# Four graph layers in one kernel: turning the attention weights by VectorE blocks and strip DMAs in place of TensorE transposes

## The chip, the cores and the metric

One Trainium2 chip, one of its cores. The metric is the device time of one execution in microseconds (us), the median over several runs.

## The reference, cut to what is computed

`x` has 2708 rows of 512 numbers and `adj` is a 2708 x 2708 matrix of weights, most of them zero; both are float32. Each of four layers computes an update of `x` from `x` and `adj` and then normalises the sum:

```python
x = layernorm(x + L0(x)); x = layernorm(x + L1(x)); x = layernorm(x + L2(x)); x = layernorm(x + L3(x))

L0: dis = (adj.sum(1) + 1e-8) ** -0.5
    (dis[:, None] * adj * dis[None, :]) @ x @ W.T + b
L1: softmax((x @ W_Q) @ (x @ W_K).T * adj / sqrt(512)) @ (x @ W_V)
L2: softmax((x @ Wq.T + bq) @ (x @ Wk.T + bk).T / sqrt(512) + adj + adj) @ (x @ Wv.T + bv)
L3: deg = max(number of non-zeros of each row of adj, 1)
    relu(((adj + I) / deg + I) @ x @ W + b)
```

## The kernel before, in words

The 2708 rows are cut into 22 tiles of 128 rows; the last tile has 20. Float32 precision on TensorE is had by splitting each operand into two float16 halves (high and low) and adding three products, high x high, high x low and low x high. So each product of 512 columns over 512 inner numbers is 12 matmuls of 128x512. The 20 rows of the last tile are copied to partitions 32 and 64, so that there one matmul does the three products.

**Start.** The weights are loaded and multiplied together where they can be (`W_Q W_K^T` and its like, "jobs" on TensorE), scaled, split and stored in DRAM (lines 896, 433). A first pass over `adj` (`first_pass`, line 313) brings one tile of rows at a time into the two halves of `arow`; VectorE sums it (`sum_row`, line 854) and ScalarE sums its magnitudes (`sum_abs`, line 686). From the degrees of all tiles `degree_factors` (line 912) makes the factors of layer 0, and no aggregation of layer 0 starts before them.

**Each layer, first stage.** GpSimd copies a tile of `x` (kept as rows in SBUF, `xrow`) to a staging buffer (line 446). TensorE turns it by four float32 transposes against an identity matrix (`turn_x`, line 539), ScalarE and VectorE write the high and low halves into `xT` (lines 722, 955), and TensorE multiplies it by the layer's weights (`project`, line 553) into `v16`, which stays in SBUF. Every projection has its turn of the next tile ahead of it.

**Each layer, second stage** (`rows` of each engine, 22 tiles). The matmul of line 592 (`use_group`) needs the weights of a tile of rows turned: `adj` in layers 0 and 3, the exponentials of the scores in layers 1 and 2. TensorE turns them in six groups of at most four 128x128 float32 transposes (`turn_group`, line 571, 22 transposes a tile) into two PSUM banks; ScalarE writes the high half (line 751) and VectorE the low half (lines 984, 991) of the group to one of four ring slots `pT`; TensorE uses the slot (64 matmuls a tile). In layer 0 the halves are also stored to DRAM (`keep_turned`, line 367), and layer 3 loads them whole (`load_turned`, line 380) and turns nothing.

In layers 1 and 2 the order on TensorE for tile t is: the scores of tile t+1 in six chunks of 512 columns (line 619, 60 matmuls of 512 columns and 12 of 148), after the third chunk the query of tile t+2 (line 602, 48 matmuls of 128 columns), two turned groups of tile t among the last chunks, and then six times "turn a group, use a group". VectorE takes each chunk out of one of three PSUM banks (lines 1021, 1023), finds its maximum (line 1028), at the end the row's maximum (lines 1036 to 1052), and between them it does the low halves, the low half of the query (lines 1001 to 1008) and the update and layer norm of tile t-1 (`update`, line 1057; `normalise`, line 1098). ScalarE does the exponentials of tile t+1 (line 769) when the last turned group of tile t is read.

The last tile of a layer turns the first two tiles of `x` for the next layer among its last groups.

**SyncE** issues nearly all DMAs in order, each behind its own wait: loads of `adj` (line 347), stores of the turned `adj`, weights, and the output.

Of the kernel before, what the change touches and what calls it, by code (L numbers as in the profile page):

```python
# [47 lines left out]
def blocks(g):  # L71

    return range(4 * g, min(4 * g + 4, TILES))
# [8 lines left out]
def over_tiles(engine, body, first=0, end=TILES):  # L82

    for t in range(first, FIRST):
        body(t, t % 2)
    with engine.Fori(FIRST, LAST - 1, 2) as t:
        body(t, 0)
        body(t + 1, 1)
    for t in range(LAST, end):
        body(t, t % 2)  # L90


def graph_layers(nc, x, adj, w0, b0, wq1, wk1, wv1, wq2, bq2, wk2, bk2, wv2, bv2, w3, b3, out):
    split_dram = nc.dram_tensor("split_weights", [6, P, 2 * KD * D], F16, kind="Internal").ap()
    turned_dram = nc.dram_tensor("turned_adjacency", [TILES, P, 2, NP], F16, kind="Internal").ap()
    V0, V1, V2, V3, M1, M2 = range(6)
    LAYERS = range(4)
# [3 lines left out]
    with ctx:  # L101
# [3 lines left out]
        def sem(name):  # L105
            return ctx.enter_context(nc.semaphore(name))


        xrow = sb("xrow", [P, TILES, D])
# [3 lines left out]

        turned = arow[:, :, :].rearrange("p s n -> p (s n)").bitcast(F16).rearrange("p (s h n) -> p s h n", s=2, h=2)
        pT = sb("pT", [P, RING, 2, 512], F16)
        qT = sb("qT", [P, 2, 2, KD, P], F16)
        w16 = sb("w16", [P, 2, KD, D], F16)
        m16 = sb("m16", [P, 2, 2, KD, D], F16)

        junk = m16[:, 1, :, :, :].rearrange("p h k n -> p (h k n)").bitcast(BF16)[:, 0:N]  # L120
        colsum = sb("colsum", [P, 2 * KD])
# [4 lines left out]

        x_stage = [qT[:, s, :, :, :].rearrange("p h k n -> p (h k n)").bitcast(F32) for s in range(2)]
        ident = sb("ident", [P, P])
        bcol = sb("bcol", [P, 2, KD])

        bk_wide = pT[:, 0, :, :].rearrange("p h n -> p (h n)").bitcast(F32).rearrange("p (k n) -> p k n", k=KD)
        ones = sb("ones", [P, P])
# [3 lines left out]
        scale = sb("scale", [P, 8])  # L136
        inv = sb("inv", [P, 8])
        xmax = sb("xmax", [P, 4])
        amax0 = sb("amax0", [P, 3])
        bound0 = sb("bound0", [P, 3])  # L140
        scale0 = sb("scale0", [P, 3])
        inv0 = sb("inv0", [P, 3])
        vq = sb("vq", [P, KD + 1])
        deg = sb("deg", [P, TILES])
        rabs = sb("rabs", [P, TILES])
        dis = sb("dis", [P, TILES])
        count = sb("count", [P, TILES])
        invdeg = sb("invdeg", [P, TILES])
        kz = sb("kz", [P, TILES])
        kout = sb("kout", [P, TILES])  # L150
        kself = sb("kself", [P, TILES])
        tmp = sb("tmp", [P, TILES])
# [9 lines left out]


        whole = [xT[:, :, :, :].rearrange("p h k n -> p (h k n)").bitcast(F32),
                 v16[:, :, :, :].rearrange("p t h n -> p (t h n)").bitcast(F32),
                 m16[:, 0, :, :, :].rearrange("p h k n -> p (h k n)").bitcast(F32)]


        SPLIT_ORDER = (M2, M1, V1, V2, V3, V0)
        split_at = [pT[:, :, :, :].rearrange("p r h n -> p (r h n)").rearrange("p (h n) -> p h n", h=2),  # L170
                    w16[:, :, :, :].rearrange("p h k n -> p h (k n)")]


        SUM_AFTER_SPLIT = (0, 1, 2, 3, 4, 5)
        TILES_SPLIT = 2 + len(SUM_AFTER_SPLIT)
        X_PARTS = 4
        x_part = [range(TILES * i // X_PARTS, TILES * (i + 1) // X_PARTS) for i in range(X_PARTS)]

        def projected_by(t):

            return (t + 1 - TILES_SPLIT) * (TILES - 2) // (TILES - TILES_SPLIT)

        def v_whole(t):

            if t < TILES - 2:
                return v16[:, t + 2, :, :].rearrange("p h n -> p (h n)").bitcast(F32)
            return m16[:, 0, t - (TILES - 2), :, :].rearrange("p k n -> p (k n)").bitcast(F32)[:, 0:D]
# [7 lines left out]

        WQ1, WK1, WV2T, WK1T, WQ2, WK2, W0, W0T, WV1, WV2, W3 = range(11)
        M2_SLOT, WQ1T, M1_SLOT = WK1, WQ2, WK2
        final = [W0T, WV1, WV2T, W3, M1_SLOT, M2_SLOT]


        bank = [ctx.enter_context(nc.psum_tensor(f"bank{i}", [P, 512], F32)) for i in range(8)]
        score_bank, turn_bank, out_bank, q_bank = bank[0:3], bank[3:5], bank[5:7], bank[7]
# [4 lines left out]
        x_in = sem("x_in")  # L207
        a0_in = [sem(f"a0_in{i}") for i in range(2)]
        pads_zero = sem("pads_zero")
# [4 lines left out]
        job_taken = sem("job_taken")  # L214
        bounds_set = sem("bounds_set")
        bounds_all = sem("bounds_all")
        dve_step = sem("dve_step")
        centred = sem("centred")
        scales_set = sem("scales_set")
        tail_split = sem("tail_split")  # L220
        group_kept = [sem(f"group_kept{r}") for r in range(RING)]
        split_hi = sem("split_hi")
        split_lo = sem("split_lo")
        split_stored = [sem(f"split_stored{i}") for i in range(2)]
# [4 lines left out]
        x_scale_set = sem("x_scale_set")  # L229
        factors_set = sem("factors_set")  # L230
        out_stored = sem("out_stored")
        w16_in = [None] + [sem(f"L{l}_w16_in") for l in (1, 2, 3)]
        m16_in = [None] + [sem(f"L{l}_m16_in") for l in (1, 2)]
        parts_in_m16 = [None, (M1,), (M2,)]


        class Layer:
            def __init__(self, l):
                def named(what):
                    return sem(f"L{l}_{what}")  # L240
                self.x_staged = named("x_staged")
                self.x_turned = named("x_turned")
                self.xT_hi = named("xT_hi")
                self.xT_lo = named("xT_lo")
                self.v_ready = named("v_ready")
                self.v_hi = named("v_hi")
                self.v_lo = named("v_lo")
                self.a_in = [[named(f"a_in{s}{h}") for h in range(2)] for s in range(2)]
                self.group_turned = named("group_turned")
                self.group_hi = named("group_hi")  # L250
                self.group_lo = named("group_lo")
                self.last_lo = named("last_lo")
                self.group_used = named("group_used")
                self.out_taken = named("out_taken")
                self.norm_step = named("norm_step")
                self.var_ready = named("var_ready")
                self.rstd_ready = named("rstd_ready")
                self.row_done = named("row_done")
                if is_attention[l]:
                    self.q_ready = named("q_ready")  # L260
                    self.q_hi = named("q_hi")
                    self.q_lo = named("q_lo")
                    self.q_step = named("q_step")
                    self.scores_ready = named("scores_ready")
                    self.scores_taken = named("scores_taken")
                    self.max_step = named("max_step")
                    self.rowmax_ready = named("rowmax_ready")
                    self.exps_done = named("exps_done")
                    self.probs_ready = named("probs_ready")
                else:  # L270
                    self.tail_copied = named("tail_copied")
                if l == 0:
                    self.v_kept = named("v_kept")
                    self.counted = named("counted")
        L = [Layer(l) for l in LAYERS]

        block = ctx.enter_context(nc.Block())

        tail_start = (TILES - 1) * P

        def copy_tail_columns(s):

            return nc.scalar.activation(
                arow[:, s, tail_start + 32:tail_start + 96].rearrange("p (c n) -> p c n", c=2)[:, :, 0:TAIL],
                arow[:, s:s + 1, tail_start:N].broadcast_to([P, 2, TAIL]), ACT.Copy)

        def cols3(ap):
            return ap.rearrange("p (k n) -> p k n", k=KD)


        @block.sync
        def _(sp):
            sp.dma_start(bcol[:, 0, :], bq2.rearrange("(k p) -> p k", p=P), allow_slow_non_contiguous=True).then_inc(small_in, 16)
            sp.dma_start(bcol[:, 1, :], bk2.rearrange("(k p) -> p k", p=P), allow_slow_non_contiguous=True).then_inc(small_in, 16)
            for i, b in enumerate((b0, bv2, b3)):
                sp.dma_start(bias[:, i, :], b.partition_broadcast(P)).then_inc(small_in, 16)
            for i, w in ((WK1, wk1), (WQ2, wq2), (WK2, wk2), (WV2, wv2), (W0, w0), (WQ1, wq1), (WV1, wv1), (W3, w3)):
                sp.dma_start(slot3(i), w.rearrange("(k p) n -> p k n", p=P)).then_inc(w_in[i], 16)

            for t in range(2):  # L300
                sp.dma_start(arow[:, t, 0:N], adj[t * P:(t + 1) * P, :]).then_inc(a0_in[t], 16)

            sp.wait_ge(pads_zero, 3)
            sp.dma_start(xrow[:, 0:TILES - 1, :],
                         x[0:N - TAIL, :].rearrange("(t p) n -> p t n", p=P)).then_inc(x_in, 16)
            for p0 in TAIL_COPIES:
                sp.dma_start(xrow[p0:p0 + TAIL, TILES - 1, :], x[N - TAIL:N, :]).then_inc(x_in, 16)

# [16 lines left out]
            for l in LAYERS:  # L325
# [79 lines left out]
                else:  # L405

                    for t in range(4):
                        load_turned(t, t % 2)
# [803 lines left out]
```

## Time and profile before

| | us |
|---|---|
| median of 3 runs | 2518.69 |
| lowest and highest | 2517.01, 2520.45 |
| the profiled execution | 2522.46 |
| span of its trace | 2520.3 |
| mean granted clock of TensorE | 0.984 |

The profiled execution is 2522.46 us as a run, of which the trace covers 2520.3 us from the first to the last instruction.

### The profile page before, as it was taken

Reading aid. Unit: us, or ns where it says so; the run is one execution under the profiler, and the core shown is the slowest. Engines: PE = TensorE matmul, PEld = TensorE weight load, DVE = VectorE, ACT = ScalarE, POOL = GpSimd, SP = SyncE. Lnnn points to the kernel's source line nnn. Section 1 sums busy time; section 2 is a strip of 40 time slices with the busy share of each in tenths; the row PEclk is TensorE's granted clock in tenths of the full one; section 3 lists DMA queues with packets and bytes.
Section 4 is the critical chain, followed back from the end, with each engine's and each line's share of the span. In section 5 each row is a group of like instructions: output and inputs, shape, how many; then the busy total and the mean of one; then the engine's idle time right before and its main releaser. Section 6 shows DMA issues by size and latency. Waiting matters only on the chain.

```text
span 2520.3 us, 37993 instructions
## 1 busy us (share of the span) xinstructions
PE 2423.3 (96%) x13948; PEld 1308.2 (52%) x13948; DVE 1247.0 (49%) x2254; ACT 594.2 (24%) x943; POOL 111.1 (4%) x193
## 2 busy tenths in 40 slices
PE   7197999999999999999999999999999999999998
PEld 4043555555555555555555555555555555544443
DVE  3886666664444444444444445555555554433323
ACT  2584222223222212222223222222222222300000
POOL 0110000002000000000001000000000000100000
PEclk9598999999999999999999999999999999999999
DMA  8674555541111111111111011111111111023332
GB/s 301 251 262 136 177 168 170 173 145 63 40 45 44 42 37 44 44 38 38 44 49 45 17 45 45 44 44 37 42 44 44 33 42 57 0 87 121 132 111 95
DMA packets 73917, 214.01 MB, mean 85 GB/s; under 512 B 6810, under 2 KB 40602, under 8 KB 67026
## 3 DMA queue, kind: packets, MB, share of 16 engines
q1 hardware_dynamic: 73150, 208.12, 24.8%
q0 software_dynamic: 720, 5.24, 0.5%
q8 instruction: 32, 0.52, 0.1%
q14 instruction: 15, 0.12, 0.0%
HBM read 170.83 MB, written 42.51 MB: 85 GB/s over the span
## 4 chain that ended last, share of the span: by engine, by line
PE 79%; issue 13%; DVE 4%; DMA 2%; ACT 0%; POOL 0%; SPq 0%; POOLq 0%; DVEq 0%
PE bank L592 36%; PE bank L619 24%; PE bank L571 6%; PE bank L553 6%; PE bank L602 5%; DMA arow<-in_adj 2%; DVE deg L856 2%; PE bank L501 1%; PE bank L539 1%; DMA v<-in_L_gnn_Wk 1%; DVE v L967 0%; DVE xmax L905 0%; PE bank L494 0%; DVE w L896 0%; DVE pT L896 0%
## 5 line engine op out<-in xcount | busy, mean ns | idle before, releaser
L592 PE MATMUL bank<-v,pT 128*128 128x512 f16 x4224 | 966.3, 380 | 3.6 <-DVE v L967 2.1
L592 PEld LDWEIGHTS bank<-v,pT 128*128 128x128 f16 x4224 | 413.7, 98 | 434.0 <-issue 3.3
L619 PE MATMUL bank<-xT,qT 128*128 128x512 f16 (+1 forms) x3168 | 631.1, 354 | 0.5 <-DVE qT L1005 0.5
L619 PEld LDWEIGHTS bank<-xT,qT 128*128 128x128 f16 x3168 | 293.2, 98 | 293.4 <-DVE qT L1005 1.0
L592 PE MATMUL bank<-v,arow 128*128 128x512 f16 x1408 | 304.1, 379 | 0.0
L984 DVE SCALAR_TENSOR_TENSOR pT<-bank,pT 128x512 f16<-128x512 f32 (+1 forms) x264 | 169.5, 642 | 223.8 <-ACT pT L751 223.8
L751 ACT ACTIVATE pT<-bank 128x512 f16<-128x512 f32 (+1 forms) x264 | 148.2, 561 | 555.2 <-PE bank L571 555.2
L553 PE MATMUL bank<-w,xT 128*128 128x512 f16 x1056 | 244.4, 382 | 9.5 <-DVE xT L955 9.0
L571 PE MATMUL bank<-ident,arow 128*128 128x128 f32 x1452 | 224.1, 273 | 11.7 <-DVE pT L984 10.8
L592 PEld LDWEIGHTS bank<-v,arow 128*128 128x128 f16 x1408 | 137.8, 98 | 166.1
L571 PEld LDWEIGHTS bank<-ident,arow 128*128 128x128 f32 x1452 | 180.8, 141 | 80.5 <-DVE pT L984 11.3
L1021 DVE TENSOR_TENSOR arow<-bank,arow 128x512 f32<-128x512 f32 x132 | 82.7, 626 | 205.9 <-PE bank L619 205.9
L1023 DVE SCALAR_TENSOR_TENSOR arow<-arow,const,bank 128x512 f32<-128x512 f32 x132 | 89.7, 680 | 160.3 <-PE bank L619 158.9
L553 PEld LDWEIGHTS bank<-w,xT 128*128 (+1 forms) x1056 | 103.6, 98 | 119.1 <-issue 12.1
L1028 DVE TENSOR_REDUCE cmax<-arow 128x1 f32<-128x512 f32 (+1 forms) x264 | 158.4, 614 | 0.0
L984 DVE SCALAR_TENSOR_TENSOR pT<-bank,scale,pT 128x512 f16<-128x512 f32 x132 | 93.0, 705 | 120.8 <-ACT pT L751 120.7
L751 ACT ACTIVATE pT<-bank,scale 128x512 f16<-128x512 f32 x132 | 85.9, 651 | 266.7 <-PE bank L571 257.4
L452 POOL TENSOR_TENSOR rstd<-vareps,mhalf 128x1 f32<-128x1 f32 x88 | 48.4, 550 | 2072.4 <-DVE vareps L1093 2072.4
L602 PEld LDWEIGHTS bank<-xT,m 128*128 128x128 f16 x2112 | 121.6, 98 | 10.4
L602 PE MATMUL bank<-xT,m 128*128 (+1 forms) x2112 | 125.1, 219 | 0.0
L769 ACT ACTIVATE arow<-arow,negmax,const 128x2708 f32<-128x2708 f32 x44 | 115.9, 2634 | 15.5 <-DVE negmax L1052 8.1
L1083 DVE TENSOR_TENSOR upd<-v 128x512 f32 (+1 forms) x22 | 15.2, 693 | 183.5 <-PE bank L592 183.5
(129 smaller groups left out, 1224.3 us busy)
## 6 DMA issues: line engine op xcount, KB each, us to landing
arow<-in_adj SPq DMA_DIRECT2D x63, 768.0 KB, 4.2
arow<-in_adj SPq DMA_DIRECT2D x63, 586.0 KB, 3.8
arow<-turned_adjacency SPq DMA_DIRECT2D x22, 1408.0 KB, 6.2
arow<-in_adj SPq DMA_DIRECT2D x21, 1354.0 KB, 6.5
turned_adjacency<-pT SPq DMA_DIRECT2D x110, 256.0 KB, 2.5
xrow<-in_x SPq DMA_DIRECT2D x1, 5376.0 KB
out_x<-xrow SPq DMA_DIRECT2D x21, 256.0 KB
split_weights<-pT POOLq DMA_DIRECT2D x3, 1024.0 KB, 4.1
```

The source lines that it names most:

```text
L553: last = nc.tensor.matmul(out_bank[s][:, :], xT[:, xh, k, bass.ds(t * P, P)], w16[:, wh, k, :], start=(n == 0), stop=(n == 3 * KD - 1))
L571: last = nc.tensor.transpose(b[:, n * P:(n + 1) * P], arow[:, s, k * P:(k + 1) * P], ident[:, :])
L592: last = nc.tensor.matmul(out_bank[s][:, :], left, v16[:, k, vh, :], start=(k == 0 and ph + vh == 0), stop=(k == TILES - 1))
L602: last = nc.tensor.matmul(q_bank[:, j * P:(j + 1) * P], m16[:, part, mh, k, j * P:(j + 1) * P], right(xh, k), start=(n == 0), stop=(n == 3 ...
L619: last = nc.tensor.matmul(score_bank[c % 3][:, 0:w], qT[:, s, qh, k, :], xT[:, xh, k, 512 * c:512 * c + w], start=(n == 0), stop=(n == 3 * ...
L751: nc.scalar.activation(pT[:, r, 0, 0:w], turn_bank[g % 2][:, 0:w], ACT.Copy, scale=2.0 ** P_BITS if is_attention[l] else scale0[:, 1:2])\
L769: nc.scalar.activation(arow[:, s, 0:N], arow[:, s, 0:N], ACT.Exp, bias=negmax[:, s:s + 1], scale=const[:, 0:1], accum_out=rowsum[:, s:s + ...
L856: nc.vector.tensor_reduce(deg[:, t:t + 1] if isinstance(t, int) else deg[:, bass.ds(t, 1)], arow[:, s, 0:N], AX.X, ALU.add).then_inc(summe ...
L984: lo = nc.vector.scalar_tensor_tensor(pT[:, r, 1, 0:w], turn_bank[g % 2][:, 0:w], factor, pT[:, r, 0, 0:w], ALU.mult, ALU.subtract)
L1021: nc.vector.tensor_tensor(a, b, a, ALU.mult).then_inc(me.scores_taken, 1)
L1023: nc.vector.scalar_tensor_tensor(a, a, const[:, 1:2], b, ALU.mult, ALU.add)\
L1028: nc.vector.tensor_reduce(cmax[:, s, c:c + 1], arow[:, s, 512 * c:512 * c + width(c)], AX.X, ALU.max)\
```

## The change

- **Turning in layers 1 and 2** (`flip`, `move`, `split_hi_of`, `split_lo_of`). No transposes on TensorE. VectorE transposes the exponentials of a tile within 32x32 blocks into `blocks`. SyncE moves strips of 32 partitions, 16 DMAs of 22 x 32 float32 a partition (2,816 bytes), into `columns`, eight of them for each half of the tile's rows. ScalarE then writes the high half and VectorE the low half, each in two parts, into `pT`, which now holds two whole tiles. TensorE waits for the whole tile and then runs all 64 matmuls.
- **x between layers.** `xrow` is gone. After `normalise`, GpSimd stores the row tile to DRAM (`finish`) and later loads it back (`load_x`). VectorE transposes it in 32x32 blocks (`flip_x`), SyncE stores it by four DMAs so that it lies turned in DRAM (`store_turned`), and fetches it for the next layer into five slots in `blocks` (`fetch_turned`). ScalarE and VectorE split it (`x_hi`, `x_low`; the low half by four instructions). 13 of the 22 tiles are split ahead of the last `update` of the layer before. Layer 0's first `x` is still turned on TensorE.
- **Layer 0** still turns `adj` on TensorE, one tile ahead, in four PSUM banks, and stores each whole tile's halves; layer 3 loads them into `pT`.
- **The count of non-zeros** moves from layer 0 to layer 1 (`nonzero`). The dot product that layer 2's row maximum needs is taken in layer 1's `flip_x`.
- **Scores** have four PSUM banks, not three.
- **Start.** Every split weight has a place of its own. `x` arrives ahead of `adj`, is scaled by row on GpSimd and turned only after all six splits. The first pass over `adj` has six slots, of which four are free only when tiles 5, 10 and 20 of `x` are staged; tiles 2 to 21 of `adj` are summed after all of `x` is split. Seven projections are done among the turns of `x`.

The diff, cut to its core (`...` where lines are left out):

```diff
-                def turn_group(t, s, g):
-                    G = t * CHUNKS + g
-                    at_least(pe, me.group_lo, G - 1)
...
+            def flip(l, t, s):
+                n = (l - 1) * TILES + t
+                dve.wait_ge(exps_done, n + 1)
+                for h in range(2):
+                    at_least(dve, moved[h], n * MOVED)
+                dve.sem_inc(flip_taken, 1)
+                nc.vector.transpose(blocks[:, :, 0:TILES - 1, :].rearrange("p g k n -> p k g n"),
+                                    arow[:, s, 0:MAIN].rearrange("p (k g n) -> p k g n", g=GROUPS, n=SQ))
+                for c in range(len(TAIL_COPIES)):
+                    last = nc.vector.transpose(blocks[:, c, TILES - 1, :], arow[:, s, MAIN:MAIN + SQ])
+                last.then_inc(flipped, 1)
...
+            def move(l, t, s):
+                n = (l - 1) * TILES + t
+                sp.wait_ge(flipped, n + 1)
...
+                for h in range(2):
+                    at_least(sp, half_lo[h], n)
...
+                    for i in (2 * h, 2 * h + 1):
+                        for g in range(GROUPS):
+                            sp.dma_start(columns[g * SQ:(g + 1) * SQ, i, :, :],
+                                         blocks[i * SQ:(i + 1) * SQ, g, :, :]).then_inc(moved[h], 16)
...
+                def split_hi_of(t, s, l=l):
+                    at_least(act, used, l * TILES + t - 1)
+                    for h in range(2):
+                        act.wait_ge(moved[h], ((l - 1) * TILES + t + 1) * MOVED)
+                        nc.scalar.activation(half_of_pT(s, h), columns[:, 2 * h:2 * h + 2, :, :], ACT.Copy, scale=2.0 ** P_BITS)\
+                            .then_inc(half_hi[h], 1)
...
+                def split_lo_of(t, s, halves_=(0, 1), l=l):
+                    for h in halves_:
+                        dve.wait_ge(half_hi[h], (l - 1) * TILES + t + 1)
+                        for i in (2 * h, 2 * h + 1):
+                            rows_i = slice(i * SQ, (i + 1) * SQ)
+                            nc.vector.scalar_tensor_tensor(pT[:, s, TILES:BLOCKS, rows_i], columns[:, i, 0:TILES - 1, :], 2.0 ** P_BITS,
+                                                           pT[:, s, 0:TILES - 1, rows_i], ALU.mult, ALU.subtract)
```

TensorE's `rows`:

```diff
+                def rows(t, s, l=l):
+                    if is_attention[l] and not is_tail(t):
+                        for c in range(CHUNKS):
+                            scores(t + 1, 1 - s, c)
+                            if c == 2 and not (isinstance(t, int) and t >= LAST):
+                                query(t + 2)
+                    aggregate(t, s)
...
+                def aggregate(t, s, l=l):
...
+                    if is_attention[l]:
+                        for h in range(2):
+                            pe.wait_ge(half_lo[h], (l - 1) * TILES + t + 1)
...
+                def project(t, s, l=l):
+                    pe.wait_ge(x_lo_done, l * TILES + t + 1)
...
+                        pe.wait_ge(v_lo, l * TILES + max(t - 3, 0))
```

ScalarE's `rows`:

```diff
+                    if is_attention[l]:
+                        split_hi_of(t, s)
+                        if not last:
+                            query_hi(t + 2, s)
+                        if not is_tail(t):
+                            exps(t + 1, 1 - s)
```

VectorE's `rows`:

```diff
+                    if is_attention[l] and not is_tail(t):
+                        for c in range(CHUNKS):
+                            if c == 0 and not first:
+                                update(t - 1, 1 - s)
+                            take_scores(t + 1, 1 - s, c)
+                            if c == 2 and not last:
+                                query_low(t + 2, s)
+                            if c in (1, 2):
+                                split_lo_of(t, s, (c - 1,))
+                            if c:
+                                chunk_max(t + 1, 1 - s, c - 1)
+                            if not first:
+                                if c == 3:
+                                    normalise(t - 1, 1 - s)
+                                if c == 4:
+                                    flip_x(t - 1, 1 - s)
+                        chunk_max(t + 1, 1 - s, CHUNKS - 1)
+                        row_max(t + 1, 1 - s)
+                        flip(l, t + 1, 1 - s)
+                        if l == 1 and not last:
+                            nonzero(t + 2, s)
+                        return
+                    if is_attention[l]:
+                        update(t - 1, 1 - s)
+                        split_lo_of(t, s)
+                        normalise(t - 1, 1 - s)
+                        flip_x(t - 1, 1 - s)
+                        return
```

SyncE's first pass over `adj`, and its end of a layer:

```diff
+            def first_pass(t):
+                i = sum_slot_of(t)
+                if t >= SUM_SLOTS:
+                    before = TILES - 3 if is_tail(t) else t - SUM_SLOTS
+                    sp.wait_ge(summed_abs, before + 1)
+                    sp.wait_ge(summed, before + 1)
+                elif i >= 2:
+                    sp.wait_ge(x_staged, sum(X_FIRST[0:min(i, 4) - 1]))
...
+                if l < 3:
+                    for t in range(X_RING):
+                        fetch_turned(l + 1, t)
+                    if is_attention[l]:
+                        store_turned(l, TILES - 2, 0)
+                    for t in range(X_RING, TILES - 1):
+                        fetch_turned(l + 1, t)
+                    store_turned(l, TILES - 1, 1)
+                    fetch_turned(l + 1, TILES - 1)
```

VectorE's end of a layer:

```diff
+                if l < 3:
+                    for t in range(X_EARLY):
+                        x_low(t, l + 1)
+                update(TILES - 1, 1)
+                normalise(TILES - 1, 1)
...
+                def x_low(t, l=l):
+                    dve.wait_ge(x_hi_done, l * TILES + t + 1)
+                    for i in range(GROUPS):
+                        rows_i = slice(t * P + i * SQ, t * P + (i + 1) * SQ)
+                        last = nc.vector.scalar_tensor_tensor(xT[:, 1, :, rows_i], x_arrived(t)[:, i, :, :], 2.0 ** X_BITS,
+                                                              xT[:, 0, :, rows_i], ALU.mult, ALU.subtract)
```

## Rows read from the trace of the kernel before

**Rows 1.** The page: busy time of TensorE, and the chain that ended last by engine.

```profile
PE 2423.3 (96%) x13948; PEld 1308.2 (52%) x13948; DVE 1247.0 (49%) x2254; ACT 594.2 (24%) x943; POOL 111.1 (4%) x193
...
PE 79%; issue 13%; DVE 4%; DMA 2%; ACT 0%; POOL 0%; SPq 0%; POOLq 0%; DVEq 0%
```

**Rows 2.** Windows by stage: layer 0's rows, the rows of layers 1 and 2, layer 3's.

```profile
core 0: us, PE busy (x) PEld busy (x) DVE busy (x) ACT busy (x) POOL busy (x), PEclk, DMA share, GB/s
...
246.90:571.60 324.70, 324.70 (x1723) 177.19 (x1722) 203.24 (x300) 81.11 (x141) 13.32 (x24) 1.00 0.51 167
...
640.50:1356.20 715.70, 715.70 (x4493) 397.23 (x4492) 310.26 (x634) 151.29 (x222) 13.94 (x25) 1.00 0.14 45
...
1425.60:2141.30 715.70, 715.68 (x4492) 397.15 (x4493) 374.88 (x826) 162.22 (x285) 13.92 (x25) 1.00 0.14 44
...
2208.90:2520.00 311.10, 304.02 (x1409) 137.66 (x1407) 99.63 (x178) 0.60 (x1) 12.05 (x22) 0.99 0.32 111
```

**Rows 3.** The chain in order of time: the same scores of two neighbouring tiles.

```profile
689.68 7.77 PE bank L619 x36
...
722.30 7.77 PE bank L619 x36
```

**Rows 4.** Timeline of TensorE: start, us, line, count, in layers 1 and 2.

```profile
677.20 0.60 PE L571 MATMUL bank<-ident,arow 128*128 128x128 f32 x4
677.64 2.75 PE L592 MATMUL bank<-v,pT 128*128 128x512 f16 x12
680.23 0.60 PE L571 MATMUL bank<-ident,arow 128*128 128x128 f32 x4
...
1368.20 0.60 PE L539 MATMUL bank<-ident,qT 128*128 128x128 f32 x4
1368.64 2.75 PE L553 MATMUL bank<-w,xT 128*128 128x512 f16 x12
...
1482.41 2.84 PE L602 MATMUL bank<-xT,m 128*128 128x128 f16 x48
...
1485.09 2.75 PE L619 MATMUL bank<-xT,qT 128*128 128x512 f16 x12
```

**Rows 5.** Groups by line and shape: count, busy us, mean ns, idle before.

```profile
L1028 DVE TENSOR_REDUCE cmax<-arow 128x1 f32<-128x512 f32 x220 | 149.0, 677 | 0.0
...
L769 ACT ACTIVATE arow<-arow,negmax,const 128x2708 f32<-128x2708 f32 x44 | 115.9, 2634 | 15.5 <-DVE negmax L1052 8.1 <-DVE negmax L1039 7.4
...
L1148 DVE TENSOR_SCALAR_CACHE_REDUCE m<-arow 128x2708 bf16<-128x2708 f32 x22 | 65.2, 2964 | 0.0
...
L1001 DVE TENSOR_SCALAR upd<-bank,vq 128x128 f32<-128x128 f32 x88 | 24.8, 345 | 69.2 <-ACT qT L760 69.2
...
L896 DVE SCALAR_TENSOR_TENSOR w<-v,scale,w 128x2048 f16<-128x2048 f32 x2 | 4.7, 2346 | 0.1
...
L708 ACT ACTIVATE w<-v,scale 128x2048 f16<-128x2048 f32 x2 | 4.0, 1994 | 0.7 <-DMA split_weights<-w 0.7
```

**Rows 6.** DMA issues: count, KB each, median us to landing.

```profile
arow<-turned_adjacency SPq DMA_DIRECT2D x22, 1408.0 KB, 6.2
...
turned_adjacency<-pT SPq DMA_DIRECT2D x22, 128.0 KB, 2.1
```

**Rows 7.** Timeline of SyncE in layer 0: start, us, two DMA issues.

```profile
243.94 0.90 SPq L347 DMA_DIRECT2D arow<-in_adj  x2
```

**Rows 8.** Windows, columns as in rows 2: weights and x arriving; layer 0's first matmuls.

```profile
20.00:46.00 26.00, 26.00 (x87) 15.45 (x86) 10.46 (x5) 4.50 (x7) 0.00 (x0) 0.91 1.04 397
...
208.50:212.80 4.30, 4.25 (x12) 1.66 (x13) 4.17 (x7) 3.96 (x8) 0.00 (x0) 0.59 0.18 61
```

**Rows 9.** Timeline of the start: first turn of x, end of the sums.

```profile
114.91 1.97 PE L539 MATMUL bank<-ident,qT 128*128 128x128 f32 x8 [49.53 <-DVE w L896]
...
187.18 0.18 DVE L1161 TENSOR_SCALAR tmp<-deg 128x22 f32<-128x22 f32 x1
```

More of the change, by code:

```diff
@@ L174, in graph_layers @@
[L174 to L181, printed above, removed]
+                 m16[:, :, :, :].rearrange("p h k n -> p (h k n)").bitcast(F32)]
+        blocks_flat = blocks[:, :, :, :].rearrange("p g k n -> p (g k n)")
+        columns_flat = columns[:, :, :, :].rearrange("p g k n -> p (g k n)")
@@ new lines, in graph_layers, with x_group, x_first @@
+        pT_whole = pT[:, :, :, :].rearrange("p s b n -> p (s b n)").bitcast(F32)
+        X_FIRST = (5, 5, 10)
+        def x_group(g):
+            where = (blocks_flat, columns_flat, pT_whole)[g]
+            return where[:, 0:X_FIRST[g] * D].rearrange("p (t n) -> p t n", t=X_FIRST[g])
+        def x_first(t):
+            for g, many in enumerate(X_FIRST):
+                if t < many:
+                    return x_group(g)[:, t, :]
+                t -= many
+            return xr[:, t, :]
@@ L275, in graph_layers @@
-        L = [Layer(l) for l in LAYERS]
-        block = ctx.enter_context(nc.Block())
[L279 to L285, printed above, removed]
+        pads_zero = sem("pads_zero")
+        flip_taken = sem("flip_taken")
+        w16_in = sem("w16_in")
@@ new lines, in graph_layers @@
+        m16_in = sem("m16_in")
+        x_back = [sem(f"x_back{r}") for r in range(X_RING)]
+        a_in = [sem(f"a_in{s}") for s in range(2)]
+        flipped = sem("flipped")
+        half_hi = [sem(f"half_hi{h}") for h in range(2)]
+        half_lo = [sem(f"half_lo{h}") for h in range(2)]
+        third_lo = [sem(f"third_lo{h}") for h in range(2)]
+        counted = sem("counted")
+        moved = [sem(f"moved{h}") for h in range(2)]
+        flip_due = sem("flip_due")
+        tail_copied = sem("tail_copied")
@@ new lines, in graph_layers, with a_loaded, x_loaded @@
+        xt_out = [sem(f"xt_out{s}") for s in range(2)]
+        xn_out = [sem(f"xn_out{s}") for s in range(2)]
+        xr_in = [sem(f"xr_in{s}") for s in range(2)]
+        XR_TAIL = 16 * len(TAIL_COPIES)
+        A_TAIL = 16 * len(TAIL_COPIES)
+        def a_loaded(l, t, s):
+            return per_slot(l, t, s, 16, A_TAIL)
+        def x_loaded(l, t, s):
+            first = XR_TAIL - 16 if l and s == 1 else 0
+            return first + per_slot(l, t, s, 16, XR_TAIL if l == 0 else 16)
+        block = ctx.enter_context(nc.Block())
@@ L300, in _ @@
[L300 to L307, printed above, removed]
-            def first_row(t):
-                return t * P if isinstance(t, int) else sp.snap(t * P)
@@ L478, in _ @@
+            for s in range(2):
+                pool.wait_ge(xn_out[s], per_slot(3, TILES - 2 + s, s))
         @block.tensor
@@ L596, in weigh, with query @@
-                def weigh(part, right):
+                    last.then_inc(v_ready, 1)
+                def query(t, l=l):
+                    at_least(pe, q_lo, (l - 1) * TILES + t)
                     for j in range(KD):
```

1250 lines of the change are left out of this document (628 added, 622 removed).

## The prediction

> **What bounds the kernel now.** First the page's busy line and its chain [rows 1]: TensorE is busy 96% of the span and holds 79% of the chain; most of the rest is "issue". A busy TensorE could still be waiting on its inputs, so next come the windows by stage [rows 2]. In layer 0 and in the 22-tile stages of layers 1 and 2 it is busy for the whole window at granted clock 1.00, while VectorE fills 310 and 375 of 716 us and ScalarE fewer. So there a microsecond taken off TensorE is a microsecond gained, as long as nobody else's round gets longer than TensorE's. Then the chain in order of time [rows 3]: the same scores come 722.30 - 689.68 = 32.62 us apart, and they are scores and aggregations without gaps.
>
> The timeline [rows 4] gives the prices, as distances from start to start, since matmuls overlap. Four transposes: 677.64 - 677.20 = 0.44 us, 0.11 each. Twelve 128x512 matmuls: 680.23 - 677.64 = 2.59, 0.216 each. The query: 1485.09 - 1482.41 = 2.68. A turn of one tile of x: 1368.64 - 1368.20 = 0.44.
>
> **What TensorE loses.** In layers 1 and 2, 22 transposes a tile: 2.42 us. The tile is then 60 x 0.216 + 12 x 0.216 x 148/512 + 2.68 + 64 x 0.216, about 30.2 us, which agrees with 32.62 - 2.42. Over 44 tiles: -106.5 us. The turns of x in layers 1 to 3: 66 x 0.44 = -29.0 us. Together -135.5 us. Layer 0's transposes stay, and layer 3 had none, so these stages keep their rate.
>
> **Does the new way fit into 30.2 us?** Work first. VectorE had 310.3/22 = 14.1 us a tile in layer 1 and 374.9/22 = 17.0 in layer 2 [rows 2]. The low halves cost about what they did (four pieces of 672 columns for six of up to 512). New is the 32x32 turn of 2688 columns. No transposition by VectorE is in the trace. Nearest is its pass over 2708 columns, 2.96 us [rows 5]; from below nothing excludes half of that, from above I take twice, 5.9. I choose 3.0, as it is one pass over as many columns, and 0.3 for the three small ones: 3.3. `flip_x` is 512 columns, 0.7. Layer 1 adds the count (2.96) and the dot product (0.8), which layer 2 loses. Sum: 14.1 + 3.3 + 0.7 + 3.8 = 21.9 and 17.0 + 4.0 - 0.8 = 20.2 us. Both fit.
>
> The Trainium skill ("VectorE: DVE Perf Modes", The three transpose paths) puts a 128x128 bf16 block turn at 311 ns; a plain 128-column instruction here takes 345 ns [rows 5], which speaks for the one-pass price; no run here shows the turn yet.
>
> But this is also a round trip, and there the waits count. I follow it from the moment X at which the second half's low parts of tile t are ready to the same moment of tile t+1. VectorE: chunk maxima, the last three chunks, the norm and `flip_x`, some ten instructions at up to 0.68 us [rows 5] with two small steps at the end, 6.2 us. Exponentials 2.63 plus the read of the sum and signals: 3.0. Turn 3.3. Strips: M. ScalarE's high half of 1408 columns, by 1.99 us for 2048 [rows 5]: 1.4, with signal 1.5. In VectorE's order the second half stands behind `query_low`, and that behind ScalarE's `query_hi`, which is queued behind the high half: 1.2 and 1.9 in layer 2 (four bias steps of 0.28 and a pass of 0.7), 0.7 and 0.7 in layer 1. Low parts: 2 x 672 columns at 2.35/2048, 1.6, and the third piece 0.3: 1.9. Sum: 19.0 + M in layer 2, and 17.5 + M in layer 1.
>
> M has no row: 16 DMAs of 90 KB from SBUF to SBUF. From below, one 1408 KB transfer lands in 6.2 us [rows 6]. From above, 16 landings of 2.1 us [rows 6] one behind another, 33.6. I take issue and the last landing: two issues on SyncE take 0.90 us [rows 7], so 16 x 0.45 + 2.1 = 9.3 us; the DMA engines themselves moved 397 GB/s [rows 8], 3.6 us for 1.44 MB, so they hide behind the issues. Nothing else stands ahead on SyncE: the load of `adj` and the four stores of x follow the strips. Rounds: 28.3 and 26.8 us, under 30.2, so TensorE remains the bound. In that case X falls before the aggregation: the query ends 10.5 us into the scores, X comes at 15.7 in layer 2, TensorE asks at 16.4. That is little room.
>
> The Trainium skill ("SBUF — State Buffer", Door 1) says 32 partitions reach only half of the SBUF ports and measured 189 GB/s for them. By it the strips need 7.6 us, M is 9.7 and the sum below is 1.6 us more. The only rate that rows show is the 397 GB/s of transfers over 128 partitions.
>
> **What it costs at the edges**, at M = 9.3. The old kernel turned group by group; the new one waits for whole tiles.
> - First tile of an attention stage: after its last scores come 1.9 (maxima) + 3.0 + 3.3 + 9.3 + 1.5 + 1.9 = 20.9 us, covered by the next scores and query, 16.4. Wait 4.5, twice: +9.0.
> - Last tile: the same 20.9, covered by one aggregation, 13.8. Wait 7.1, twice: +14.2.
> - Layer 0 to 1: tile 20's `flip_x` ends 5 us into the last aggregation, its store goes ahead of the first fetch on SyncE, and the first x arrives at about 9.6. Then VectorE does 13 `x_low` of four small instructions (0.28 each, 1.15 us a tile), to 26; update, norm, turn and constants, to 31.5; and only then v's first low half, 33.5. TensorE's aggregation and four projections last to 24.1, and the fifth waits: +9.4. In the other two changes the first x is split 6 us earlier: about 2 each. Less the 1 or 2 us that stood there before: +12 in all.
> - After such waits the clock falls: with layer 0's first matmuls the granted clock was 0.59, and twelve took 4.3 us where 2.59 is usual [rows 8]. Three waits of 7 to 9 us: +5.
> - The last store goes out from GpSimd: +1 (estimate; range 0 to 3).
>
> **The start.** TensorE's first turn of x waits 49.5 us for the splits and stands at 114.9; the sums over `adj` end at 187.2 [rows 9]. Now six splits follow each other at VectorE's 2.35 us [rows 5] and end near 89. Turns with seven projections: 22 x 0.44 + 7 x 2.6 with a slow beginning, to about 125. Only then VectorE sums 20 tiles at 2.96, to 184; loads at 397 GB/s take 3.5 us each and start at 118 for tiles 4 onward, which gives 181 for the same tile. So the sums end about where they did: 0, between -5 and +15, since a `load` is released only by VectorE. The factors get six more small steps (+1). Layer 0's first tile must be split whole before TensorE gets its order of turns: +3.5.
>
> **Sum.** -135.5 + 9.0 + 14.2 + 12 + 5 + 1 + 4.5 = -89.8 us. The profiled execution would be 2522.5 - 89.8 = 2432.7 (span 2430.5); it was 3.8 above the median, so the median is 2518.7 - 89.8 = 2429.
>
> **Rivals.**
> 1. *The round of VectorE, strips and ScalarE becomes the bound in layer 2 alone.* It takes M + turn over 14.5 us: the turn at 5.9, or M at 12.5. For: the room is 1.9 us of a sum of seven estimates. Against: each wait is taken at a row's price. At M = 12.5: 22 x (31.5 - 30.2) + 4 x 3.2 = +41, so 2470; up to 2513.
> 2. *Slower: the strips land slowly.* If each strip takes more than its issue, both layers run at M's pace: the time over the forecast is 22(M - 12.7) + 22(M - 11.2) + 4(M - 9.3), and that eats 89.8 at M = 13.6. At M = 16 (one strip a 0.87 us): 72.6 + 105.6 + 26.8 = +205, so 2634. For: no DMA from SBUF to SBUF is in the trace, and 2.1 us for 128 KB shows how much is fixed. Against: those fixed parts overlapped in the start at 397 GB/s.
> 3. *Edges hidden.* M = 6.2, x comes early, the sums are 10 us sooner: 2429 - 12.4 - 10 - 12 = 2395.
> 4. *No change*, if gains and a long start cancel: it would need a start 90 us longer, and all of `adj` passes in 70.
>
> **Numbers.** Forecast 0.58 (2405 to 2455), rival 1 0.17, rival 2 0.11, rival 3 0.12, rival 4 0.02. Faster 0.87, same 0.02 (within 0.2%, about 5 us, is what a measurement of this kernel can't tell from no change), slower 0.11. The range 2398 to 2505 leaves out rivals 2 and 4, half of rival 3 and the end of rival 1, 0.20.
>
> **What would show it.** Layers 1 and 2: the same scores 30.2 us apart and no wait of TensorE on `half_lo` in the middle tiles. The turn: one VectorE instruction near 3.0 us. Strips: 16 issues in 7 us, moved 9 us after the turn. Waits of TensorE of 4 to 5 us ahead of aggregation 0 and about 7 ahead of aggregation 21. A wait near 9 us in layer 1's fifth projection. Layer 0's first aggregation near 212. Wrong would be: a turn at two columns' price, strips that land later than they are issued, or a VectorE so full that the scores wait for a bank.

## The result and the profile after

The changed kernel takes 2458.72 us (median of 4 runs, 2456.27 to 2459.52), against 2517.85 for the kernel before in runs beside it (4 runs, 2513.29 to 2520.45): a ratio of 0.9765, 95% interval 0.9748 to 0.9782. It is faster, by 59 us and not by the forecast 90. The profiled execution spans 2457.6 us where that of before spans 2520.3, so 62.7 us less.

The page after, with busy time by engine and the chain by engine, as in [rows 1]:

```profile
PE 2301.5 (94%) x12716; PEld 1165.5 (47%) x12716; DVE 1432.1 (58%) x2659; ACT 562.8 (23%) x723; POOL 193.1 (8%) x304
...
PE 74%; DVE 8%; ACT 5%; SPq 5%; issue 4%; DMA 3%; POOL 1%; DVEq 0%; ACTq 0%; POOLq 0%
```

TensorE lost 121.8 us of busy time, twice what the time fell by (62.7). New in the chain are ScalarE and SyncE's queue ("SPq", 5%), and VectorE has 8% of it where it had 4%. The windows of the two attention stages, from after the projection to the last aggregation's end, answer to [rows 2]:

```profile
core 0: us, PE busy (x) PEld busy (x) DVE busy (x) ACT busy (x) POOL busy (x), PEclk, DMA share, GB/s
637.10:1323.60 686.50, 666.89 (x4001) 341.19 (x4000) 472.56 (x845) 140.64 (x121) 35.62 (x63) 0.99 0.43 122
1384.50:2079.00 694.50, 668.68 (x4000) 341.00 (x4001) 452.42 (x920) 151.56 (x187) 35.63 (x63) 0.98 0.41 116
```

TensorE is no longer busy for the whole window: 19.6 and 25.8 us are idle. VectorE's work is nearly what was forecast (21.9 x 22 = 482 and 20.2 x 22 = 444 us). The groups by line that the change brings (count, busy, mean ns, idle before), and the strips among the DMA issues (count, KB, median us to landing):

```profile
L1025 DVE STREAM_TRANSPOSE blocks<-arow 128x2688 f32<-128x2688 f32 x44 | 131.0, 2978 | 133.5 <-ACT arow L864 133.5
L1028 DVE STREAM_TRANSPOSE blocks<-arow 128x32 f32<-128x32 f32 x132 | 15.6, 170 | 0.0
L829 ACT ACTIVATE pT<-columns 128x1408 f16<-128x1408 f32 x88 | 121.3, 1379 | 617.6 <-DMA columns<-blocks 617.6
L725 PE MATMUL bank<-v,pT 128*128 128x512 f16 x5632 | 1256.3, 382 | 47.6 <-DVE pT L1091 45.4 <-issue 2.2
```

```profile
columns<-blocks SPq DMA_DIRECT2D x704, 88.0 KB, 2.1
```

The turn costs 2.98 us, one pass, as chosen. A strip lands in 2.1 us, as taken. Yet the aggregations (L725) waited 45.4 us for `half_lo`. The timeline of one round in layer 2 shows the way from the turn to there:

```profile
1560.61 2.98 DVE L1025 STREAM_TRANSPOSE blocks<-arow 128x2688 f32<-128x2688 f32 x1 [3.07 <-ACT arow L864]
1563.51 0.35 DVE L1028 STREAM_TRANSPOSE blocks<-arow 128x32 f32<-128x32 f32 x3
1564.03 10.02 SPq L422 DMA_DIRECT2D columns<-blocks  x16
...
1575.58 1.38 ACT L829 ACTIVATE pT<-columns 128x1408 f16<-128x1408 f32 x1 [3.68 <-DMA columns<-blocks]
...
1579.18 0.69 DVE L1123 TENSOR_TENSOR qT<-upd,qT 128x512 f16<-128x512 f32 x1
1579.79 1.62 DVE L1087 SCALAR_TENSOR_TENSOR pT<-columns,pT 128x672 f16<-128x672 f32 x2
1581.42 0.21 DVE L1091 SCALAR_TENSOR_TENSOR pT<-columns,pT 32x64 f16<-32x64 f32 x1
...
1590.93 2.98 DVE L1025 STREAM_TRANSPOSE blocks<-arow 128x2688 f32<-128x2688 f32 x1 [3.07 <-ACT arow L864]
```

The sixteen issues take 10.02 us, 0.63 each instead of 0.45. The small turns end at 1563.86, the second high half starts at 1575.58: M is 11.7 us, not 9.3. The turns stand 30.32 us apart. In layer 2 nineteen rounds from 1443.67 to 2022.91 take 30.49 us each; in layer 1 it is 30.21, TensorE's own. The aggregations, from TensorE's timeline (start, us, wait in brackets): one pair inside each layer, then all that waited over 2 us.

```profile
740.09 13.98 PE L725 MATMUL bank<-v,pT 128*128 128x512 f16 x64
770.30 13.98 PE L725 MATMUL bank<-v,pT 128*128 128x512 f16 x64
...
1551.45 13.97 PE L725 MATMUL bank<-v,pT 128*128 128x512 f16 x64 [0.57 <-DVE pT L1091]
1581.79 13.97 PE L725 MATMUL bank<-v,pT 128*128 128x512 f16 x64
...
677.99 15.65 PE L725 MATMUL bank<-v,pT 128*128 128x512 f16 x64 [7.97 <-DVE pT L1091]
1306.86 16.93 PE L725 MATMUL bank<-v,pT 128*128 128x512 f16 x64 [11.64 <-DVE pT L1091]
1427.48 16.36 PE L725 MATMUL bank<-v,pT 128*128 128x512 f16 x64 [10.00 <-DVE pT L1091]
2063.29 15.90 PE L725 MATMUL bank<-v,pT 128*128 128x512 f16 x64 [12.69 <-DVE pT L1091]
```

The four edge waits (at the first and last tile of each attention stage) are 42.3 us together, where 23.2 were forecast. Behind each the 64 matmuls take 1.7 to 3.0 us longer than 13.98, at a granted clock of 0.82 to 0.89 in these four stretches. The account by stage, forecast and measured (span):

| Stage | forecast | measured |
|---|---|---|
| start to the end of layer 0 | +4.5 | -3.2 |
| the two attention stages | -78.3 | -50.4 (-29.2, -21.2) |
| the three projections | -17.0 | -17.0 |
| layer 3 and the end | +1 | +7.8 |
| sum | -89.8 | -62.7 |

So 28 us of gain are missing in the attention stages: 19.1 at the edges, 19 x 0.28 = 5.3 in layer 2's rounds, 4 in the slower clock behind the waits (8.9, where the 5 forecast had the fifth projection in it too).

### The profile page after: what moved, and what is told of

The parts are those of the page before. It is cut to its first block, busy times and chain, and to the rows that moved or that the text cites. A ratio compares the mean times of both kernels' runs of the same rounds, so it can differ in the third digit from the quotient of the medians.

```text
span 2457.6 us, 34258 instructions
## 1 busy us (share of the span) xinstructions
PE 2301.5 (94%) x12716; PEld 1165.5 (47%) x12716; DVE 1432.1 (58%) x2659; ACT 562.8 (23%) x723; POOL 193.1 (8%) x304
## 4 chain that ended last, share of the span: by engine, by line
PE 74%; DVE 8%; ACT 5%; SPq 5%; issue 4%; DMA 3%; POOL 1%; DVEq 0%; ACTq 0%; POOLq 0%
PE bank L725 43%; PE bank L687 17%; PE bank L660 6%; SPq L422 4%; PE bank L672 4%; PE bank L703 2%; ACT junk L789 2%; ACT arow L864 1%; DVE pT L1087 1%; DVE cmax L1146 1%; PE bank L605 1%; DMA columns<-blocks 1%; DMA blocks<-x_turned 1%; ACT qT L854 1%; DMA arow<-in_adj 1%
## 5 line engine op out<-in xcount | busy, mean ns | idle before, releaser
L725 PE MATMUL bank<-v,pT 128*128 128x512 f16 x5632 | 1256.3, 382 | 47.6 <-DVE pT L1091 45.4
L725 PEld LDWEIGHTS bank<-v,pT 128*128 128x128 f16 x5632 | 552.0, 98 | 686.9 <-issue 67.4
L829 ACT ACTIVATE pT<-columns 128x1408 f16<-128x1408 f32 x88 | 121.3, 1379 | 617.6 <-DMA columns<-blocks 617.6
L1025 DVE STREAM_TRANSPOSE blocks<-arow 128x2688 f32<-128x2688 f32 x44 | 131.0, 2978 | 133.5 <-ACT arow L864 133.5
L1099 DVE SCALAR_TENSOR_TENSOR pT<-bank,ascale,pT 128x512 f16<-128x512 f32 x132 | 89.9, 684 | 170.0 <-ACT pT L846 169.9
L660 PEld LDWEIGHTS bank<-w,xT 128*128 128x128 f16 x1056 | 103.4, 99 | 137.2 <-issue 10.8
L1087 DVE SCALAR_TENSOR_TENSOR pT<-columns,pT 128x672 f16<-128x672 f32 x176 | 142.6, 852 | 37.0 <-ACT pT L829 37.0
L846 ACT ACTIVATE pT<-bank,ascale 128x512 f16<-128x512 f32 x132 | 85.6, 651 | 248.3 <-PE bank L703 248.3
L703 PE MATMUL bank<-ident,arow 128*128 128x128 f32 x484 | 77.4, 282 | 42.4 <-DMA arow<-in_adj 29.3
L703 PEld LDWEIGHTS bank<-ident,arow 128*128 128x128 f32 x484 | 63.2, 146 | 68.4 <-DMA arow<-in_adj 30.3
```

What stands on the lines that cost most here:

```text
L660: last = nc.tensor.matmul(b[:, :], xT[:, xh, k, bass.ds(t * P, P)], w16[:, wh, k, :], start=(n == 0), stop=(n == 3 * KD - 1))
L703: last = nc.tensor.transpose(b[:, n * P:(n + 1) * P], arow[:, s, k * P:(k + 1) * P], ident[:, :])
L725: last = nc.tensor.matmul(out_bank[s][:, :], pT[:, s, ph * TILES + k, :], v16[:, k, vh, :], start=(k == 0 and ph + vh == 0), stop=(k == TI ...
L829: nc.scalar.activation(half_of_pT(s, h), columns[:, 2 * h:2 * h + 2, :, :], ACT.Copy, scale=2.0 ** P_BITS)\
L1025: nc.vector.transpose(blocks[:, :, 0:TILES - 1, :].rearrange("p g k n -> p k g n"), arow[:, s, 0:MAIN].rearrange("p (k g n) -> p k g n", g ...
L1087: nc.vector.scalar_tensor_tensor(pT[:, s, TILES:BLOCKS, rows_i], columns[:, i, 0:TILES - 1, :], 2.0 ** P_BITS, pT[:, s, 0:TILES - 1, rows_ ...
```

## The experiments

M is the time from the end of the turn to the start of the second high half. Theory A: M is set by SyncE's issues, 0.63 us each one behind another. Theory B: it is set by the bytes of the strips, or by ScalarE and VectorE around them. Kernels before ran beside each group, at 2515.47 and 2517.19 us. All differences below are to the changed kernel's 2458.72, whose own kernel before ran at 2517.85; so differences under some 3 us say nothing by themselves.

**Strips issued by two engines.** Strips 1 and 3 of the four are issued by ScalarE instead of SyncE.

```diff
-                    for i in (2 * h, 2 * h + 1):
+                    for i in (2 * h,):
...
+                        i = 2 * h + 1
+                        for g in range(GROUPS):
+                            act.dma_start(columns[g * SQ:(g + 1) * SQ, i, :, :],
+                                          blocks[i * SQ:(i + 1) * SQ, g, :, :]).then_inc(moved[h], 16)
```

> Half of the strips (one of the two 32-row groups of each half, 8 of 16 DMAs) is issued by ScalarE, right ahead of its two high halves; the other 8 stay on SyncE. Theory A, the issues set the strips' time (16 at 0.63 us one behind another, 10.0 us, then 2 us of landing): from the turn's end to the second high half it is about 7.5 us in place of 11.7, TensorE's four waits ahead of an aggregation (8.0, 11.6, 10.0, 12.7 us) lose some 4 us each, layer 2's round falls under TensorE's 30.2 us, which gives back 5.8 us more; about 2434. Theory B, the strips' bytes set it (32 partitions at a time, 143 GB/s): two queues share what there is, 11.7 us stays, 2459 within 3.

Measured: 2441.31 us (2440.72 to 2443.24), ratio 0.9706 (0.969 to 0.9722). Its timeline, one round of layer 2:

```profile
1585.13 0.35 DVE L1035 STREAM_TRANSPOSE blocks<-arow 128x32 f32<-128x32 f32 x3
1585.59 5.63 ACTq L831 DMA_DIRECT2D columns<-blocks  x8
1585.73 5.68 SPq L422 DMA_DIRECT2D columns<-blocks  x8
...
1594.40 1.38 ACT L836 ACTIVATE pT<-columns 128x1408 f16<-128x1408 f32 x1 [1.62 <-DMA columns<-blocks]
```

M is now 1594.40 - 1585.48 = 8.9 us. It doesn't halve: on two queues an issue takes 0.71 us and a landing 3.2 (median) instead of 2.1. The four edge waits are 5.35, 7.88, 7.41 and 7.67, 14.0 less, and layer 2's pace is 30.21, TensorE's. That is A, with M at 8.9 and not at the 7.5 that A expected, and with 17.4 of its 25 us.

**Half the bytes.** Each strip moves 11 of its 22 blocks of columns (`0:TILES // 2`); the rest of the exponentials is not moved, so that part of the computation is left out. One small memset at the start is added. The count of issues stays.

```diff
-                            sp.dma_start(columns[g * SQ:(g + 1) * SQ, i, :, :],
-                                         blocks[i * SQ:(i + 1) * SQ, g, :, :]).then_inc(moved[h], 16)
+                            sp.dma_start(columns[g * SQ:(g + 1) * SQ, i, 0:TILES // 2, :],
+                                         blocks[i * SQ:(i + 1) * SQ, g, 0:TILES // 2, :]).then_inc(moved[h], 16)
```

> Each of the 16 strips carries only the first half of its columns (11 of 22 blocks, 1,408 bytes a partition); the rest of the tile's weights is stale, so this kernel leaves out half of what is moved. Count and order of all instructions stay. Theory A (issue): 16 issues still take 10 us, 2459 within 3. Theory B (bytes): they take 5 to 6 us, the four waits lose 4 to 5 us each and layer 2's round is covered, about 2434.

Measured: 2456.89 us (2455.99 to 2458.57), ratio 0.9767 (0.975 to 0.9783). The issues don't change:

```profile
1565.72 10.04 SPq L423 DMA_DIRECT2D columns<-blocks  x16
...
1577.09 1.38 ACT L830 ACTIVATE pT<-columns 128x1408 f16<-128x1408 f32 x1 [3.70 <-DMA columns<-blocks]
```

M is 1577.09 - 1565.55 = 11.5. The bytes are not what the round waits for; B's first half falls. Its second half falls with the strips on two queues: there M shrank while ScalarE's and VectorE's pieces kept their length, and the second high half still waited for the strips (1.62 us).

**Fewer x ahead of the update.** `X_EARLY`, the number of `x_low` ahead of the last tile's update, is 6 instead of 13.

```diff
-X_EARLY = 13
+X_EARLY = 6
```

> Only 6 tiles of the next layer's x, not 13, are split ahead of a layer's last update. Theory A: TensorE's wait of 7.3 us in layer 1's fifth projection stands there because VectorE splits 13 tiles first and does v's first low half only after the update; it falls to about 1 us, with the clock 1 us more, the other two layer changes stay within 1 us: 2451. Theory B: the wait is set by the transfers of x (first one in 5.7 us after its issue); then no change, 2459 within 3, or slower where a projection now waits for its x.

Measured: 2450.58 us (2447.49 to 2452.66), ratio 0.9737 (0.9721 to 0.9754). The fifth projection of layer 1, first in the changed kernel and then in this one:

```profile
586.34 13.88 PE L660 MATMUL bank<-w,xT 128*128 128x512 f16 x57 [7.33 <-DVE v L1071]
```

```profile
580.88 19.37 PE L660 MATMUL bank<-w,xT 128*128 128x512 f16 x89 [0.29 <-DVE v L1071]
```

Seven `x_low` of 1.16 us (4 x 0.289) ahead of v's first low half were the wait. That step stands as forecast.

**The last store by SyncE.** The last tile's output is stored by SyncE instead of GpSimd.

```diff
+            sp.wait_ge(row_done, 4 * TILES)
+            sp.dma_start(out[MAIN:N, :], xn[0:TAIL, 1, :]).then_inc(last_out, 16)
+            sp.wait_ge(last_out, 16)
...
+                if l == 3 and is_tail(t):
+                    return
```

> The last tile's output is stored by SyncE in place of GpSimd. From the last DMA issue to the end of the span the changed kernel shows 7.2 us, the kernel before 1.9. Theory A: this is GpSimd's store at the end, so the end comes some 5 us sooner, 2454. Theory B: the end waits for something else on GpSimd and nothing changes, 2459 within 2.

Measured: 2457.32 us (2452.02 to 2461.26), ratio 0.9768 (0.975 to 0.9786): by the runs inconclusive, since they spread over 9 us. By the profiles, from the last output row's end (`xn`) to the end of the span it is 1.96 us before the change, 8.1 after it and 5.0 here. GpSimd's store is 3.1 of the 6.1 us; what the other 3 are stays open.

**The turn made twice.** One more turn of 2688 columns in every tile, 2.98 us of VectorE's time in the round and nothing else.

```diff
+                nc.vector.transpose(blocks[:, :, 0:TILES - 1, :].rearrange("p g k n -> p k g n"),
+                                    arow[:, s, 0:MAIN].rearrange("p (k g n) -> p k g n", g=GROUPS, n=SQ)).then_inc(turned_once, 1)
+                dve.wait_ge(turned_once, n + 1)
```

> The changed kernel with the turn of 2688 columns made twice in each of the 44 tiles: 3.0 us more work for VectorE in the round, nothing else. Round theory: in layer 2 the round of VectorE, strips and ScalarE (30.5 us) is already what sets the pace, so all 3.0 show in each of its 22 tiles (+66); in layer 1 the round is about 1.5 us shorter than in layer 2, 29.0 against TensorE's 30.2, so 3.0 makes it 32.0, +1.8 in each tile (+39); 3.0 at each of the four edge waits, of which two per layer (+12, partly counted already). About +110, 2568. Work theory: VectorE is busy for 24 of 30 us, so 3 more are hidden in the middle tiles, and only the edges show: +12, 2471.

Measured: 2566.12 us (2565.72 to 2566.43), ratio 1.0193 (1.0178 to 1.0209). Two aggregations of layer 1, two tiles apart, and two of layer 2, six apart:

```profile
907.20 13.97 PE L726 MATMUL bank<-v,pT 128*128 128x512 f16 x64 [1.41 <-DVE pT L1095]
...
970.77 13.97 PE L726 MATMUL bank<-v,pT 128*128 128x512 f16 x64 [1.47 <-DVE pT L1095]
...
1674.76 15.66 PE L726 MATMUL bank<-v,pT 128*128 128x512 f16 x64 [3.25 <-DVE pT L1095]
...
1875.79 15.66 PE L726 MATMUL bank<-v,pT 128*128 128x512 f16 x64 [3.18 <-DVE pT L1095]
```

The pace is 31.8 us in layer 1 and 33.5 in layer 2, as the rounds 29.0 + 3.0 and 30.5 + 3.0 say. These are means: single rounds of layer 2 lie between 30.3 and 36.7 us. VectorE had a third of its time free in these stages, and 3 us more of it cost 2.4 a tile: the round counts, not the work.

**TensorE's transposes put back.** 22 transposes of a constant tile into a free bank beside each aggregation; the turn by VectorE and the strips stay.

```diff
+                        if is_attention[l]:
+                            for n, _k in enumerate(blocks_of(g)):
+                                nc.tensor.transpose(bank[4][:, n * P:(n + 1) * P], ident[:, :], ident[:, :])
```

> The changed kernel with 22 transposes of a constant tile into a free bank put back on TensorE in each of the 44 tiles, beside the aggregation: it undoes the saving of TensorE alone, while the turn by VectorE, the strips and everything else stay. If TensorE is the bound, the saving was 2.42 us a tile: +106 us less what its waits hide, which is 0.3 in each of layer 2's 22 tiles and up to 2.4 ahead of the two aggregations 21: about +95, 2553. If the saving was mostly lost to the longer round, putting it back costs little: under +50, below 2510.

Measured: 2550.12 us (2548.15 to 2552.35), ratio 1.0127 (1.0111 to 1.0142). The groups by line, the aggregations and the transposes put back:

```profile
L728 PE MATMUL bank<-v,pT 128*128 128x512 f16 x5632 | 1287.5, 381 | 2.2 <-issue 2.2
...
L723 PE MATMUL bank<-ident 128*128 128x128 f32 x968 | 150.8, 275 | 34.9 <-DVE pT L1094 34.9
```

All 34.9 us of wait stand at the four edges (7.98, 8.25, 10.52, 8.17); between them there is none. The sum closes: 106.5, less 42.3 - 34.9 = 7.4 at the edges, less the 5.3 of layer 2's longer rounds, is 93.8; the span grew by 93.2. So the saving on TensorE was priced right. The new way by itself, with this cover, costs the attention stages only its edges and the slower matmuls behind them.

**The three single changes together.**

> The three single changes together: half of the strips issued by ScalarE, X_EARLY 6 instead of 13, and the last tile's output stored by SyncE. Alone they gave 2441.3, 2450.6 and 2457.3 us, that is 17.4, 8.1 and 1.4 (by the span 3.1) under the changed kernel's 2458.7. If they act at separate places (strips: the rounds and the four edges; X_EARLY: the layer change alone; last store: the end), they add: about 2431. If the wait in layer 1's fifth projection had already gone with the faster strips, X_EARLY adds nothing and it is about 2439.

Measured: 2423.18 us (2421.55 to 2426.39), ratio 0.9627 (0.9614 to 0.964): faster than the kernel before by 3.7% and than the changed kernel by 35.5 us, 8.6 more than the parts add to (17.4 + 8.1 + 1.4). Some 3 of the 8.6 lie in the change from layer 1 to layer 2. With the strips on two queues alone, TensorE waits there for v's first low half:

```profile
1330.69 19.59 PE L660 MATMUL bank<-w,xT 128*128 128x512 f16 x90 [2.93 <-DVE v L1078]
```

The changed kernel waits 0.36 there. The faster strips bring TensorE to that point earlier, and `X_EARLY` 6 takes the wait away. Another 2.7 us lie in the end of layer 0 (565.82 against 568.49), which none of the three changes touches; it lies anywhere between 565.8 and 570.1 in kernels that are alike up to there. The other 3 us stay open. The four edge waits remain:

```profile
664.29 15.47 PE L731 MATMUL bank<-v,pT 128*128 128x512 f16 x64 [5.36 <-DVE pT L1104]
1289.27 15.30 PE L731 MATMUL bank<-v,pT 128*128 128x512 f16 x64 [7.92 <-DVE pT L1104]
1405.13 15.40 PE L731 MATMUL bank<-v,pT 128*128 128x512 f16 x64 [7.39 <-DVE pT L1104]
2029.83 15.37 PE L731 MATMUL bank<-v,pT 128*128 128x512 f16 x64 [7.72 <-DVE pT L1104]
```

## Why the prediction was right, and where it was off

Right in sign and in the main mechanism, and 30 us too hopeful. The time, 2459, lies in the range, but 4 us above the 2405 to 2455 that stood for the forecast itself, between it and rival 1's 2470. That TensorE stays the bound in the middle tiles held in layer 1 and not in layer 2. Some of it is luck: the start came out 7.7 us better than forecast and layer 3 with the end 6.8 worse.

- **What TensorE loses** (-135.5): holds. The transposes put back cost what they were priced at, and layer 1's pace is 30.21 for a forecast of 30.2. Busy time fell by 121.8 only, in part because the same matmuls took 8.9 us longer behind the edge waits.
- **The turn** (3.3): measured 2.98 + 0.35. The trace agrees with the one-pass price. The figure from the Trainium skill ("VectorE: DVE Perf Modes", The three transpose paths), 311 ns for a 128x128 bf16 turn, pointed the same way: in float32, 32 columns took 170 ns here and 512 took 706.
- **M** (9.3) was the mis-sized term: 11.7. The 0.45 us of an issue came from [rows 7], two loads of `adj` from DRAM; a strip from SBUF to SBUF takes 0.63. The landing and the claim that the DMA engines' work hides behind the issues hold. Why a strip's issue costs more than a load's is not shown; it is not the bytes. The Trainium skill ("SBUF — State Buffer", Door 1) has 189 GB/s for 32 partitions, by which the bytes would take an estimated 7.6 us. This case doesn't show that as a limit, since half the bytes changed M by 0.2.
- **The rounds**: 19.0 + M = 30.7 in layer 2, measured 30.5; 17.5 + M = 29.2 in layer 1 (the terms given for it add to 17.3, so 29.0), and 3 us more made it 31.8. The other estimates of the sum were good. Turn and M together are 15.0, just over rival 1's point of 14.5: it had begun, and took 0.28 us a tile.
- **The edges** (23.2) were the failed step: 42.3. M alone adds 4 x 2.4 = 9.6. The rest is work of VectorE that the chain of 20.9 us left out. In the first tiles the low parts of the second half stand behind `query_low`, although the round's own sum had that term: in layer 2 they start at 1425.48 and not at the high half's end, 1422.65 (2.8 us), and in layer 1 it is 1.1 us.

```profile
1421.27 1.38 ACT L829 ACTIVATE pT<-columns 128x1408 f16<-128x1408 f32 x1 [3.60 <-DMA columns<-blocks]
...
1425.48 1.62 DVE L1087 SCALAR_TENSOR_TENSOR pT<-columns,pT 128x672 f16<-128x672 f32 x2
```

The maxima of the last tiles were taken at 1.9 us. They took 4.5 and 5.5 (last scores' end 1281.25 to exponentials 1285.71, and 2036.63 to 2042.12), because VectorE had the previous tile's output (L1215) and its turn (L1227) between them, in layer 1 also its dot product (L1222). Together that is 9.6 + 3.9 + 6.2 = 19.7 for the 19.1 that were missing.

```profile
1281.27 0.54 DVE L1215 TENSOR_SCALAR xn<-y,mv,rstd 128x512 f32<-128x512 f32 x1
...
1283.52 0.71 DVE L1227 STREAM_TRANSPOSE xt<-xn 128x512 f32<-128x512 f32 x1
...
1285.71 2.65 ACT L864 ACTIVATE arow<-arow,negmax,const 128x2708 f32<-128x2708 f32 x1 [8.15 <-DVE negmax L1157]
...
2042.12 2.65 ACT L864 ACTIVATE arow<-arow,negmax,const 128x2708 f32<-128x2708 f32 x1 [7.97 <-DVE negmax L1164]
```

- **The layer changes** (+12): together with the turns of x -17.0, measured -17.0. The wait in layer 1's fifth projection is 7.33 for a forecast of 9.4.
- **Cold clock** (+5): 8.9 behind the four edge waits, where three waits were counted, one of them the fifth projection's. There the first twelve matmuls add 1.4: they took 4.0 us where 2.59 is usual, at a granted clock of 0.64.
- **The start** (+4.5): -3.2. The first aggregation comes at 207.88 (208.55 before) and not near 212. From the step behind the last sum (185.90; 187.18 before) to there it is 22.0 us, 21.4 before: +0.6, where the six small steps and the splitting of a whole tile were taken at 4.5. The last sum waits 5.1 us for its load of `adj`, so the loads set when the sums end. That moment is not steady: in the seven kernels of the experiments, alike up to there (but for one memset in one of them), the step comes between 185.87 and 190.30 and the first aggregation between 208.08 and 212.41. The other 2.5 us of the -3.2 lie in layer 0's rows and stay open.
- **The end** (+1, range 0 to 3): +6.1. GpSimd's store explains 3.1, and 3 stay open. Layer 3's rows took another 1.7 us, though they were to keep their rate; that stays open too.

Rival 2 (strips slower than their issue) didn't come: landings stay at 2.1 us. Rival 3 fell with M, 11.7 and not 6.2. Rival 4, no change, fell with the time.

## What to carry to other kernels

A transfer made of many small DMAs can be set by its number of issues on one queue, as here. Price an issue by a row of just that kind of DMA, and halve the bytes to see whether they matter. Split over two engines' queues it got shorter here, though not by half. When work leaves the busiest engine for a round through other engines, price the round and not their busy time, and price each edge with everything that stands in the order of the engine between: it shows there first. A constant tuned for the old timing (here how many splits of x precede an update) is worth looking at again once the stage around it gets shorter.

## What the runs showed of the chip

- A DMA of 88 KB between 32 and 32 partitions of SBUF takes 0.63 us to issue on SyncE, and still 0.63 at half its size; the load of `adj` took 0.45 [rows 7]. With two engines issuing at once it is 0.71 each, and the median landing goes from 2.1 to 3.2 us.
- The 32x32 turn by VectorE costs one pass: 2978 ns for 2688 columns of 4 bytes, 706 for 512, 170 for 32.
- After a wait of 8 to 13 us, 64 matmuls take 15.6 to 16.9 us instead of 14.0. After the 5 to 8 us waits of the last kernel it is 15.3 to 15.5. In the kernel that turns twice it is 15.7 after a wait of 3.25 us, and still 13.97 after one of 1.41.
